# Dividing out a finished tile inside the next tile's first unit, and one copy fewer of the running maximum

## The diff under test

`finish` is split in three steps, and the sums of a finished tile are divided out in `peaks` of the next tile's first unit, a step ahead of each of three drains there. That unit is unrolled from the inner loop, so VectorE's unit stands twice in the program; the number of units of the coming tile is loaded in it. In the first tile the steps work on ones, and `ft_p` has one more row for that. After the last tile the three steps are done alone. In `peaks` the running maximum is written once (to PSUM) instead of twice, `mdiff` becomes the old maximum less the maximum of this unit, and ScalarE makes min(that, 0) of it with a Relu ahead of the exponential.

```diff
@@ activations (ScalarE), once for each unit
             def fading(seen):
                 act.wait_ge(s_md, seen + 1)
                 act.sem_inc(s_settled_act, 1)
-                act.activation(fade[:], mdiff[:], ACT.Exp).then_inc(s_fade, 1)
+                act.activation(mdiff[:], mdiff[:], ACT.Relu, scale=-1.0)
+                act.drain()
+                act.activation(fade[:], mdiff[:], ACT.Exp, scale=-1.0).then_inc(s_fade, 1)
@@ VectorE
-            def peaks(ring, first, old, new, seen):
+            def peaks(ring, first, old, new, seen, ended=None):
...
                 dve.tensor_tensor(wide(top4[:]), attention(ring, 0, 4), attention(ring, 4, 8), ALU.max
                                   ).then_inc(s_attr_free, 1)
+                if ended:
+                    inverse(*ended)
                 dve.drain()
                 dve.tensor_tensor(top2[:], top4[:, 0:2 * CH], top4[:, 2 * CH:4 * CH], ALU.max)
+                if ended:
+                    quotient(*ended)
                 dve.drain()
                 dve.tensor_tensor(top1[:], top2[:, 0:CH], top2[:, CH:2 * CH], ALU.max)
-                dve.drain()
-                for copy in (top2[:, 0:CH], after):
-                    dve.scalar_tensor_tensor(out=copy, in0=before, scalar=pen[:, bass.ds(first, 1)], in1=top1[:],
-                                             op0=ALU.add, op1=ALU.max)
-                dve.drain()
-                dve.scalar_tensor_tensor(out=mdiff[:], in0=before, scalar=pen[:, bass.ds(first, 1)], in1=top2[:, 0:CH],
+                if ended:
+                    outcome(*ended)
+                dve.drain()
+                dve.scalar_tensor_tensor(out=after, in0=before, scalar=pen[:, bass.ds(first, 1)], in1=top1[:],
+                                         op0=ALU.add, op1=ALU.max)
+                dve.scalar_tensor_tensor(out=mdiff[:], in0=before, scalar=pen[:, bass.ds(first, 1)], in1=top1[:],
                                          op0=ALU.add, op1=ALU.subtract).then_inc(s_md, 1)
+                dve.drain()
                 here = attention(ring).rearrange("p (s c) o -> p s c o", s=SLOT)
...
+            def inverse(tile, unit):
+                dve.reciprocal(rden[:].rearrange("p (c o) -> p c o", o=FEAT), ended_sums(unit)[:, :, 0, :])
+
+            def quotient(tile, unit):
+                dve.tensor_tensor(ratio[:].rearrange("p (c o) -> p c o", o=FEAT), ended_sums(unit)[:, :, 1, :],
                                   rden[:].rearrange("p (c o) -> p c o", o=FEAT), ALU.mult)
+
+            def outcome(tile, unit):
                 dve.tensor_reduce(ft_p[:, bass.ds(tile, 1), :].rearrange("p a f -> p (a f)"),
                                   ratio[:].rearrange("p (i o) -> p o i", o=FEAT), AX_X, ALU.add)
...
+            def one_unit(remaining, tile):
...
+                weighted(here, u)
+                if tile is not None:
+                    dve.reg_mov(coming, dve.value_load(levels[0:1, bass.ds(tile + 1, 1)], min_val=1, max_val=E))
+                rest_one(even, held, u + LEAD)
+                peaks(following, within, even, odd, u + 1, None if tile is None else (tile, odd))
+                rest_two(even, u + LEAD)
+                scaled(fourth, later, u + 3)
+                dve.reg_add(step, step, 1)
+                accumulate(even, u)
+
             with dve.Fori(0, NT) as t:
                 n = dve.snap(units, min_val=1, max_val=E)
...
-                finish(t, units, last)
+                one_unit(lambda: dve.reg_add(left, n, 0), t)
+                with dve.Fori(1, n) as level:
+                    one_unit(lambda: dve.reg_sub(left, n, level), None)
+                dve.reg_add(units, coming, 0)
```

More of the change, by code:

```diff
@@ L232, in gnn_kernel @@
         ratio = sb("ratio", [P, CH])
-        ft_p = sb("ft_p", [P, NT, FEAT])
+        ft_p = sb("ft_p", [P, NT + 1, FEAT])
         x2 = sb("x2", [P, NG, FEAT])
@@ L623, in _ @@
                 pool.indirect_dma_start(ft_nat, bass.IndirectOffsetOnAxis(ap=ids[:, t:t + 1], axis=0),
-                                        ft_p[:, t, :], None).then_inc(s_out, 16)
+                                        ft_p[:, t + 1, :], None).then_inc(s_out, 16)
             pool.wait_ge(s_out, 16 * NT)
@@ L1402, in _ @@
             dve.memset(acc[:], 0.0)
+            dve.memset(pair[:, 1, :], 1.0)
             dve.memset(pen[:, 0:1], -3e38)
@@ L1447, in peaks @@
                                   ).then_inc(s_attr_free, 1)
+                if ended:
+                    inverse(*ended)
                 dve.drain()
                 dve.tensor_tensor(top2[:], top4[:, 0:2 * CH], top4[:, 2 * CH:4 * CH], ALU.max)
+                if ended:
+                    quotient(*ended)
                 dve.drain()
                 dve.tensor_tensor(top1[:], top2[:, 0:CH], top2[:, CH:2 * CH], ALU.max)
+                if ended:
+                    outcome(*ended)
                 dve.drain()
-                for copy in (top2[:, 0:CH], after):
-                    dve.scalar_tensor_tensor(out=copy, in0=before, scalar=pen[:, bass.ds(first, 1)], in1=top1[:],
-                                             op0=ALU.add, op1=ALU.max)
+                dve.scalar_tensor_tensor(out=after, in0=before, scalar=pen[:, bass.ds(first, 1)], in1=top1[:],
+                                         op0=ALU.add, op1=ALU.max)
+                dve.scalar_tensor_tensor(out=mdiff[:], in0=before, scalar=pen[:, bass.ds(first, 1)], in1=top1[:],
+                                         op0=ALU.add, op1=ALU.subtract).then_inc(s_md, 1)
                 dve.drain()
-                dve.scalar_tensor_tensor(out=mdiff[:], in0=before, scalar=pen[:, bass.ds(first, 1)], in1=top2[:, 0:CH],
-                                         op0=ALU.add, op1=ALU.subtract).then_inc(s_md, 1)
                 here = attention(ring).rearrange("p (s c) o -> p s c o", s=SLOT)
@@ L1479, in accumulate, with ended_sums @@
                                   .unsqueeze(2).broadcast_to([P, FEAT, 2, FEAT]), ALU.mult).then_inc(s_accd, 1)
-            def finish(tile, units, unit):
-                parts = pair[:, bass.ds(unit, 1), :].rearrange("p r (c m o) -> p (r c) m o", m=2, o=FEAT)
-                dve.reciprocal(rden[:].rearrange("p (c o) -> p c o", o=FEAT), parts[:, :, 0, :])
-                dve.drain()
-                dve.tensor_tensor(ratio[:].rearrange("p (c o) -> p c o", o=FEAT), parts[:, :, 1, :],
+            def ended_sums(unit):
+                return pair[:, bass.ds(unit, 1), :].rearrange("p r (c m o) -> p (r c) m o", m=2, o=FEAT)
+            def inverse(tile, unit):
+                dve.reciprocal(rden[:].rearrange("p (c o) -> p c o", o=FEAT), ended_sums(unit)[:, :, 0, :])
+            def quotient(tile, unit):
+                dve.tensor_tensor(ratio[:].rearrange("p (c o) -> p c o", o=FEAT), ended_sums(unit)[:, :, 1, :],
                                   rden[:].rearrange("p (c o) -> p c o", o=FEAT), ALU.mult)
-                dve.reg_mov(units, dve.value_load(levels[0:1, bass.ds(tile + 1, 1)], min_val=1, max_val=E))
-                dve.drain()
+            def outcome(tile, unit):
                 dve.tensor_reduce(ft_p[:, bass.ds(tile, 1), :].rearrange("p a f -> p (a f)"),
                                   ratio[:].rearrange("p (i o) -> p o i", o=FEAT), AX_X, ALU.add)
-                dve.drain()
             for u in range(2):
@@ L1511, in _ @@
             dve.reg_mov(units, dve.value_load(levels[0:1, 0:1], min_val=1, max_val=E))
+            coming = dve.alloc_register("dve_coming")
+            def one_unit(remaining, tile):
+                u = dve.snap(step, min_val=0, max_val=MANY)
+                even = dve.snap(u % 2, min_val=0, max_val=1)
+                odd = dve.snap((u + 1) % 2, min_val=0, max_val=1)
+                held = dve.snap(u % SETS, min_val=0, max_val=SETS - 1)
+                later = dve.snap((u + 3) % SETS, min_val=0, max_val=SETS - 1)
+                here = dve.snap(u % RING, min_val=0, max_val=RING - 1)
+                following = dve.snap((u + 1) % RING, min_val=0, max_val=RING - 1)
+                fourth = dve.snap((u + 3) % RING, min_val=0, max_val=RING - 1)
+                remaining()
+                dve.reg_alu(left, left, 2, ALU.min)
+                within = dve.snap(dve.snap(left, min_val=1, max_val=2) - 1, min_val=0, max_val=1)
+                weighted(here, u)
[7 more added lines that the diff above has]
+                accumulate(even, u)
@@ L1512, in _ @@
             with dve.Fori(0, NT) as t:
                 n = dve.snap(units, min_val=1, max_val=E)
[L1514 to L1532, removed]
@@ L1533, in _ @@
-                ended = dve.snap(step, min_val=1, max_val=MANY)
-                last = dve.snap((ended + 1) % 2, min_val=0, max_val=1)
-                finish(t, units, last)
+                one_unit(lambda: dve.reg_add(left, n, 0), t)
+                with dve.Fori(1, n) as level:
+                    one_unit(lambda: dve.reg_sub(left, n, level), None)
```

(8 more changed lines are left out.)

## The computation

```python
w_m = (efeat @ W_msg + b_msg).reshape(E, in_f, -1)
w_a = (efeat @ W_attn + b_attn).reshape(E, in_f, -1)
h_src = feat[src][:, :, None]
e1 = w_m * h_src
e2 = w_a * h_src
seg_max = jax.ops.segment_max(e2, dst, num_segments=N)
ex = jnp.exp(e2 - seg_max[dst])
denom = jax.ops.segment_sum(ex, dst, num_segments=N)
attn = ex / denom[dst]
ft = jax.ops.segment_sum(e1 * attn, dst, num_segments=N)
return ft.sum(axis=1)
```

## Baseline

| | |
|---|---|
| median of 3 runs (lowest, highest) | 2530.37 us (2525.17, 2531.87) |
| the profiled execution's own time | 2534.32 us |
| its span | 2532.5 us |
| TensorE (PE) busy in the span | 1874.0 us, 74% |
| VectorE (DVE) busy | 2048.0 us, 81% |
| ScalarE (ACT) busy | 1409.8 us, 56% |
| GpSimd (POOL) busy | 1292.1 us, 51% |
| mean granted TensorE clock | 0.909 |

### Its profile

How to read it: one execution, slowest core, us unless ns; L and a number is a source line. 1 busy time by engine, 2 the same in 40 slices (tenths; PEclk the granted TensorE clock), 3 DMA queues, 4 the chain that set the end, 5 groups by cost and what they waited for, 6 DMA issues and landing times.

```text
span 2532.5 us, 38506 instructions
## 1 busy us (share of the span) xinstructions
PE 1874.0 (74%) x5872; PEld 706.1 (28%) x5873; DVE 2048.0 (81%) x3403; ACT 1409.8 (56%) x4967; POOL 1292.1 (51%) x1556
## 2 busy tenths in 40 slices
PE   3646666677982788888888888888888888877881
PEld 1111111132341233333333333333333333333330
DVE  5969999951012799999999999999999999998983
ACT  5234444210102677676776767676767667676661
POOL 2200000425556776666666666666666666666643
PEclk9879888888975799999999999999999999999896
DMA  2010000000001110100000101111000001001110
GB/s 29 20 28 0 0 0 0 2 12 18 11 12 16 12 11 9 10 11 10 10 10 10 10 10 10 10 10 10 10 10 9 10 9 9 10 9 10 9 7 10
DMA packets 87256, 26.29 MB, mean 10 GB/s; under 512 B 63117, under 2 KB 84223, under 8 KB 87103
## 3 DMA queue, kind: packets, MB, share of 16 engines
q0 software_dynamic: 37824, 18.62, 6.8%
q1 hardware_dynamic: 49327, 6.96, 1.8%
q10 hardware_dynamic: 80, 0.43, 0.1%
HBM read 23.30 MB, written 2.51 MB: 10 GB/s over the span
## 4 chain that ended last, share of the span: by engine, by line
issue 27%; DVE 24%; PE 17%; DVEq 15%; ACT 5%; POOLq 5%; POOL 4%; DMA 1%; PEldq 1%; ACTq 0%; PEld 0%; SPq 0%
PE pair L808 12%; DVE eo L1431 7%; ACT eo L995 5%; DVE hot L1160 4%; DVEq L1448 3%; DVE top L1446 3%; PE pw L795 2%; DVE top L1449 2%; DVE rden L1484 2%; DVEq L1456 2%; DVE eo L1469 2%; POOLq L566 1%; DVEq L1431 1%; DVEq L1485 1%; DVE top L1451 1%
## 5 line engine op out<-in xcount | busy, mean ns | idle before, releaser
L617 POOL DMA_INDIRECT nbr<-table,rec x960 | 964.9, 1005 | 462.0 <-issue 259.8
L808 PE MATMUL pair<-eo,ident 128*128 128x512 f32 x1856 | 904.5, 633 | 123.4 <-DVE eo L1469 120.7
L995 ACT ACTIVATE eo<-pw,nbr 128x32 f32<-128x32 f32 x3776 | 683.8, 405 | 0.0
L808 PEld LDWEIGHTS pair<-eo,ident 128*128 128x128 f32 x1856 | 365.7, 202 | 604.8 <-issue 588.7
L1431 DVE TENSOR_TENSOR eo<-pw,nbr 128x1024 f32 (+1 forms) x357 | 416.6, 1214 | 44.2 <-PE pw L795 43.6
L795 PE MATMUL pw<-wk,termsT 100*128 100x512 bf16 x954 | 288.5, 384 | 126.8 <-issue 64.5
L984 ACT ACTIVATE eo<-eo 128x2048 f32<-128x2048 f32 x117 | 223.5, 1910 | 206.2 <-DVE eo L1460 206.2
L1160 DVE TENSOR_SCALAR hot<-iota_key,near_key 128x500 bf16<-128x500 f16 x974 | 276.8, 348 | 37.5 <-PE bank L660 28.3
L1469 DVE TENSOR_TENSOR eo<-eo x232 | 272.8, 1216 | 31.4 <-issue 27.6
L1460 DVE TENSOR_TENSOR eo<-eo,bank (+1 forms) x117 | 266.3, 2276 | 0.0
L660 PE MATMUL bank<-hot 128*128 128x500 bf16 x488 | 153.3, 433 | 133.2 <-DVE hot L1160 93.0
(11 more groups left out here) (243 smaller groups left out, 1833.4 us busy)
## 6 DMA issues: line engine op xcount, KB each, us to landing
nbr<-table,rec POOLq DMA_INDIRECT x960, 2.4
rec<-unit_recs SPq DMA_DIRECT2D x122, 8.0 KB, 1.7
attr<-in_edge_attr_dram,rec POOLq DMA_INDIRECT x120, 2.6
unit_recs<-place SPq DMA_DIRECT2D x27, 64.0 KB, 1.6
shared<-key_row SPq DMA_DIRECT2D x1, 1600.0 KB, 6.7
counts<-in_dst_dram SPq DMA_DIRECT2D x1, 448.0 KB
counts<-in_src_dram SPq DMA_DIRECT2D x1, 448.0 KB
place<-in_src_dram,at_i POOLq DMA_INDIRECT x26, 2.6
```

What stands on the lines that cost most here:

```text
L617: pool.indirect_dma_start(nbr[:, b, j * FEAT:(j + 1) * FEAT], None, table, bass.IndirectOffsetOnAxis(ap=rec[:, b, j:j + 1], axis=0)).then_ ...
L808: mm = pe.matmul(total, ident[:], eo[:, ring, j * 2 * CH:(j + 1) * 2 * CH], start=False, stop=(j == SLOT - 1), skip_group_check=True)
L995: done = act.activation(eo[:, ring, lo:lo + wide], pw[:, j - 4, c * wide:(c + 1) * wide], ACT.Copy, scale=nbr[:, held, j * FEAT + c:j * FE ...
```

## On the chip

The edit saved 3.6% of the run time.

The changed kernel takes 2437.81 us (median of 8 runs, 2435.72 to 2447.08) against 2530.49 us for the kernel before in the same comparison (8 runs, 2525.17 to 2533.2): a ratio of 0.9642, 95% interval 0.9628 to 0.9655, or 92.7 us less.

A forecast was written before the change was run, and what follows sets the result against it. The prediction took VectorE's queue to set the pace until the loop of ScalarE and TensorE binds. Its sum was 2530 - 47 + 3 - 20 = about 2466 us; it predicted 2464 us, range 2430 to 2505 us.

The forecast's parts named there:

- The idle queue: At each tile end, VectorE's idle time around the division's steps, 1.9 us, should go; the 2.75 us of work stays.
- the tile ends: Between two tiles: division work moves into gaps of the running maximum; 25 tiles give 47 us, less 2.75 us.
- The empty first turn: In the first tile, division steps with nothing finished to divide: costs 2.75 us, taken off the tile ends' 47 us.
- The maximum written once: In each unit, one of three scalar_tensor_tensor goes: at most 35 to 45 us over 117 units, counted half, 20 us.
- ScalarE: In each unit, added Relu and drain, about 0.65 us, fit inside its 1.78 us wait for the subtraction and cost nothing.
- The doubled loop body: Instruction supply worsens: 1.15 us idle before all 117 units, 135 us, time near 2590 us; slower by over 0.3%: chance 0.06.

## Looking back

### Why the prediction was right, and where it was too small

The prediction said faster, by 64 us; measured were 92.7 us (2530.49 to 2437.81 us). The main cause is the one it named first, the place of the division of a finished tile; what it mis-sized is that term.

**The main cause.** Dividing between two tiles held up VectorE and, behind it, TensorE. Moved into gaps of the next tile's first unit, with the running maximum left as it was, the division took the kernel from 2524.09 to 2457.03 us (68.6 us in the loop over the units). The complete change shortened a tile's first unit from 18.62 to 15.16 us in the mean, which is 83 us of the 93.5 us that the loop became shorter.

**The idle queue.** The prediction counted 0.18 + 0.57 + 1.15 = 1.90 us of idle VectorE for each tile end: before the product, before the reduction and before the next unit's first product. That was right: the three gaps, 44.4 us in the stretch from 1000 to 2500 us, fell to 0.3 us. The drains make only a part of them. Before the reduction the queue also loads the number of units (0.30 us) into a register, and before the next unit's product it takes the loop's branch and seven register and semaphore instructions.

**The step that was mis-sized.** The prediction gave the tile ends 47 us: 25 times the 1.9 us of idle VectorE, and nothing for what TensorE loses. It checked this against one first unit, of 17.69 us, which was the shortest; the mean of the 24 was 18.62 us. In 18 of them VectorE also waited later in the same unit for a product of TensorE, 22.5 us in all or 0.94 us for each of the 24: TensorE had stood idle for 4.7 us during the division, and its next eight matmuls took up to 6.66 us at a granted clock down to 0.55, against 3.60 us at 1.00 for the eight behind them. After the change that pause is gone, the eight matmuls take 3.67 us, and VectorE waits 0.5 us in all 24 first units together. With the division still in the first unit but ahead of its products, the idle queue is nearly gone (0.33 us for each tile) while TensorE stands idle for 3.0 us: the wait was back at 23.4 us, the first unit took 16.70 us, and the loop was 31.4 us longer than with the division behind the products. So of the 3.46 us by which the first unit became shorter, 1.92 us came with the division still ahead of the products and 1.54 us only with the division behind them. By cause, 1.90 us are idle queue, 0.92 us this wait and about 0.22 us the saved instruction of every unit. The rest, 0.4 us, is at least in part overlap: the 2.74 us of division now lengthen a unit by only 15.16 - 12.70 = 2.46 us.

**The empty first turn.** The prediction took off 2.75 us for dividing ones in the first tile. From the first products of the loop to the first scaled sums the kernel before took 13.75 us, 1.27 us of them a wait for TensorE, and the changed kernel 14.53 us. Of the two halves of the change, the one with the empty turn took 14.88 us and the one without it 12.76 us. So the empty turn cost 0.8 to 1.8 us, less than its work.

**The maximum written once.** The prediction expected 0.30 to 0.40 us a unit and halved the sum of about 40 us to 20, because TensorE and ScalarE have little slack. Alone it saved 16 us, so the size was about right, but the reason was only half of it. The ordinary unit fell by 0.22 us and not by 0.40 us, because the gap ahead of the first instruction after the drain grew from 0.20 to 0.35 us: the instruction that now comes first writes to a place chosen at run time, and two register instructions stand before it where there was one. Exchanging the two instructions took the gap back to 0.21 us and the loop down by 9.7 us, about half of what the gap is worth; the rest went into waits of VectorE for TensorE, as the prediction had feared. The slow second units of a tile, up to 13.74 us at a clock of 0.80, are no loss of this term: with the division moved alone they take up to 13.72 us, with the maximum written once alone at most 12.76 us.

**ScalarE.** The Relu and its drain cost nothing that shows, as forecast: they add 0.48 us to a unit, and ScalarE still waits up to 1.5 us for the subtraction in each.

**The doubled loop body.** The prediction's way to a slower kernel, 1.15 us of idle VectorE before every unit, did not come about: before the first products of 107 units VectorE idles 0.0 us in all, where it idled 26.5 us at 23 tile starts before. (The 2590 us given for it does not follow from its own terms; 2466 + 135 is 2601 us.)

### What to carry to other kernels

In this kernel, work that must happen now and then in a pipelined loop was cheapest behind the instruction that feeds the next engine, in a gap where the queue has something else to run. Its price ahead of that instruction was its own time, the idle queue around it (drains, a register load, the loop's branch), and what the starved engine lost afterwards, which showed as a wait of another instruction later in the unit. That last part differed from tile to tile, from nothing to 1.6 us. So price such a stop by the mean over all its occurrences, not by one example.

### What the runs showed of the hardware

- After 4.7 us (kernel before) or 3.0 us (division ahead of the products) in which TensorE did nothing, its next eight matmuls took 5.1 to 6.7 us instead of 3.6 us, at a granted clock of 0.71 to 0.54 instead of 1.00. The engine that needs their results waited 0 to 1.9 us for it, 0.94 and 0.97 us in the mean (22.5 and 23.4 us in 24 tiles).
- Between a drain and VectorE's next instruction the engine was idle for 0.20 us with one register instruction between them, and for 0.35 us with two. Behind another instruction the register instruction cost nothing (0.0 us of idle).
- Between the product and the reduction of the division VectorE was idle for 0.57 us with a drain and the load of the number of units (0.30 us in its queue) between them, and for 0.17 us with the drain alone. Behind the products of a unit, with 2.4 us of work ahead of it, the load cost no idle time.
- Two scalar_tensor_tensor of 0.48 us without a drain between them started 0.40 us apart. (The Trainium skill, "VectorE: DVE Perf Modes", section "The DRAIN you can't avoid", says that the next instruction waits until the pipeline is empty, but that one which is not held starts earlier; the trace agrees with the second, by 0.08 us.)
- With a drain between the two activations of ScalarE (Relu, then the exponential, 0.42 us each) the second started 0.06 us after the end of the first, and no table was loaded between them.
